# The first gathers of a second edge phase, taken from a table that lacks the last node block

### What does this kernel compute?

```python
n = _ln(_mlp(node_feat, ...)); e = _ln(_mlp(edge_feat, ...))
for s in range(S):
    ce = jnp.concatenate([e, n[senders], n[receivers]], axis=-1)
    e = e + _ln(_mlp(ce, edge_blk_w0[s], ...))
    agg = jax.ops.segment_sum(e, receivers, num_segments=num_nodes)
    cn = jnp.concatenate([n, agg], axis=-1)
    n = n + _ln(_mlp(cn, node_blk_w0[s], ...))
return _mlp(n, dec_w0, dec_b0, dec_w1, dec_b1)
...
agg = msg_sum / jnp.maximum(deg, 1.0)[:, None]      # twice, then layer norms
return agg @ W_l + b + x @ W_r
```

### What does the change do?

For chunks 0 to 3 of phase two the rows are gathered from a second table, `early_tab`, that holds zeros for the last node block and gets the others as they are made. PE adds the last block's rows from `tabn` by six matmuls with one-hots that DVE compares from the sender numbers. The sender numbers of all chunks lie in SBUF from the start (`src_all`). `agg2` is cleared by ACT in 13 pieces within phase one. SP's and DVE's first work for phase two, and the pair keys, stand before the end of phase one in their programs.

```diff
+EARLY = SLOTS
...
                 def gather_deep(c, k, u):
-                    pool.wait_ge(stored, stored_n)
-                    pool.wait_ge(slot(s, "idx_in", u), 16 * k + 16)
-                    wait(pool, used, c - SLOTS + 1)
+                    rows_tab = tab
+                    if p == 1 and c < EARLY:
+                        rows_tab = early_tab
+                        pool.wait_ge(nb["side"], 16 * NB)
+                        pool.wait_ge(PH[0]["rows_in"], NCH + c - SLOTS + 1)
+                    else:
+                        pool.wait_ge(stored, stored_n)
+                        wait(pool, used, c - SLOTS + 1)
+                    pool.wait_ge(st["src_in"], 16)
                     for t in tiles_of(c):
                         nc.gpsimd.indirect_dma_start(
-                            out=g_deep[c % SLOTS][:, t, :], out_offset=None, in_=tab,
-                            in_offset=bass.IndirectOffsetOnAxis(ap=idx_ring[u][:, t:t + 1], axis=0),
+                            out=g_deep[rows_slot(p, c)][:, t, :], out_offset=None, in_=rows_tab,
+                            in_offset=bass.IndirectOffsetOnAxis(ap=src_all[:, c * TILES + t:c * TILES + t + 1], axis=0),
                         ).then_inc(rows_at(s, c)[0], 16)
...
             with pool.Else():
                 edge_phase(0, 0)
-                clear()
                 edge_phase(1, 0)
...
                     act.dma_start(send_tab[1].rearrange("(t p) d -> p t d", p=P)[:, lo:lo + n, :],
                                   tabn[:, 0:n, 0, :]).then_inc(nb["stored"], 16)
+                    if not g and b < NB - 1:
+                        act.dma_start(early_tab.rearrange("(t p) d -> p t d", p=P)[:, lo:lo + n, :],
+                                      tabn[:, 0:n, 0, :]).then_inc(nb["side"], 16)
...
+            def wipe(i):
+                act.wait_ge(nb["kept"], 16 * len(BATCHES))
+                act.wait_ge(nb["stored"], 16 * len(BATCHES))
+                nc.scalar.activation(agg2[:, i * SWEEP:(i + 1) * SWEEP], bc(zero[:, :], [P, SWEEP]),
+                                     ACT.Copy).then_inc(st["pool_set"], 1)
...
+                def late_rows(c):
+
+                    pe.wait_ge(nb["evac"], 2 * NB)
+                    for hf in range(2):
+                        for t in range(TILES_OF[-1]):
+                            i = hf * TILES_OF[-1] + t
+                            pe.wait_ge(early["one_hots"], c * len(early_oh) + i + 1)
+                            mm(ps_pre[1][hf * D:(hf + 1) * D, :], tabn[:, t, 0, :], early_oh[i],
+                               start=False, stop=False).then_inc(early["used"], 1)
...
                     if not g:
                         pe.wait_ge(slot(s, "prw_in", u), 32 * k + 32)
                         pe.wait_ge(s["ohf"], c + 1)
+                        if p == 1 and c < EARLY:
+                            late_rows(c)
...
+            def late_one_hots(c):
+
+                dve.wait_ge(early["rows_in"], 16 * c + 16)
+                for hf in range(2):
+                    for t in range(TILES_OF[-1]):
+                        i = hf * TILES_OF[-1] + t
+                        wait(dve, early["used"], (c - 1) * len(early_oh) + i + 1)
+                        v.tensor_scalar(early_oh[i], early_rows[:, hf * HALF:(hf + 1) * HALF], late_row[:, t:t + 1], None,
+                                        ALU.is_equal).then_inc(early["one_hots"], 1)
+
+            def begin_second(c):
+
+                if c == END + 1:
+                    dve.wait_ge(PH[0]["rows_in"], NCH)
+                    for n in range(DEPTH):
+                        receivers_one_hot(1, n, 0, n)
+                    late_one_hots(0)
+                if c == END + 2:
+                    pair_keys()
...
+                    if not g and 0 < c + 2 < EARLY:
+                        late_one_hots(c + 2)
...
                         (body_a, body_b)[p](c, c // 2, c % 4)
+                        if p == 0:
+                            begin_second(c)
```

More of the change, by code:

```diff
@@ L49 @@
 STEPS = (6, 9)
+WIPE = 2
 SPAN = 13
@@ L72 @@
           [(f"{n}{s}", D, 1) for n in ("nb0_", "ngam", "nbet") for s in range(3)] +
[L73 removed]
+          [("dec_b0", D, 1), ("s_b1", D_SAGE, 1), ("win_row", WROWS, 1), ("late_row", P, TILES_OF[-1])])
 PACKED = sum(c for _, _, c in PIECES)
@@ L104, in build @@
         recv_parts = [dram(f"recv_parts{s}", (NT * P * PARTS, D), bf16) for s in range(2)]
+        early_tab = dram("early_tab", (NT * P, D))
         sage_tab = [dram(f"sage_tab{s}", (NT * P, D_NODE)) for s in range(2)]
@@ L144, in build @@
         enc_w0, nenc_w0, gam_stack, win_row = W["enc_w0"], W["nenc_w0"], W["gam_stack"], W["win_row"]
+        late_row = W["late_row"]
         dec_w0, dec_b0, dec_w1, dec_b1 = W["dec_w0"], W["dec_b0"], W["dec_w1"], W["dec_b1"]
@@ L188, in build @@
         newton_i = sb("newton_i", [P, LANES], i32)
+        src_all = sb("src_all", [P, NCH * TILES], i32)
         idx_ring = [sb(f"idx_ring{u}", [P, TILES], i32) for u in range(DEPTH)]
@@ L209, in build @@
         g_ring, gd_ring, z_enc, z_blk = edge_slots[0:2], edge_slots[2:4], edge_slots[4:8], edge_slots[8:10]
+        early_rows = arena[:, arena_at[0]:arena_at[0] + CHUNK].bitcast(i32)
         attr_ring = [part(HALF, rows=2 * D_EDGE) for u in range(DEPTH)]
@@ L233, in build @@
         iota_all = extra[:, 0:NPAD]
+        early_oh = [extra[:, i * HALF:(i + 1) * HALF] for i in range(2 * TILES_OF[-1])]
         sweep_words = extra[:, NPAD:NPAD + TILES * SWEEP]
@@ L291, in build @@
                               if not n.startswith(("attr", "enc", "e1_out", "blk_zt", "blk_e1")))
-        counting = " e1_in0 e1_in1 src_in keyed lo pair_oh paired cleared halved out0 out1"
+        counting = " e1_in0 e1_in1 keyed lo pair_oh paired cleared halved out0 out1"
         PH = [sems(f"p{p}", (names, block_only + counting, sums, sums)[p]) for p in range(4)]
         edges_done = sem("edges_done")
-        nb = sems("nb", "deg pre h y sq var newton z zt t n tab evac split parts stored kept recv "
+        nb = sems("nb", "deg pre h y sq var newton z zt t n tab evac split parts stored kept side "
                         "dec own x1 x1t x1f rows inverted")
+        early = sems("early", "rows_in one_hots used")
         sg = sems("sg", "in0 in1 in2 weighed even odd zeroed aggd pre h tab x1 rows stored parts own out_ready")
@@ L347, in rows_at, with rows_slot @@
             return s[f"gathered{c % SLOTS}"], 128 * (c // SLOTS) + 16 * len(tiles_of(c))
+        def rows_slot(p, c):
+            return (p * NCH + c) % SLOTS
         def y_bank(i):
@@ L443, in _, with indices @@
             sp.dma_start(dst_em_i, I["dst_em"]).then_inc(st["later_in"], 16)
-            def indices(p, g, c, k, u):
+            def indices(p, c, k, u):
                 s = PH[p]
[L447 to L450, removed]
+                wait(sp, slot(s, "gathered", u), 128 * k)
                 sp.dma_start(idx_ring[u][:, :], I["src_em"][bass.ds(c, 1)].rearrange("a p t -> (a p) t")
                              ).then_inc(slot(s, "idx_in", u), 16)
-                if g and p < 2:
+                if p < 2:
                     wait(sp, slot(s, "gathered_d", u), 128 * k)
@@ L456, in indices @@
                                  ).then_inc(slot(s, "idxd_in", u), 16)
-            for c in range(2):
-                indices(0, 0, c, 0, c)
+            sp.dma_start(src_all[:, :], I["src_all"]).then_inc(st["src_in"], 16)
             sp.wait_ge(st["biases"], 1)
@@ L484, in store_sage, with windows @@
                 sp.dma_start(sage_tab[s].rearrange("(t p) d -> p t d", p=P), src[:, :, :]).then_inc(sg["stored"], 16)
+            def windows(p, c, k, u, blocks):
+                s = PH[p]
+                h0 = sp.value_load(base_i[0:1, bass.ds(2 * c, 1)], min_val=0, max_val=N_NODES - 1)
+                h1 = sp.value_load(base_i[0:1, bass.ds(2 * c + 1, 1)], min_val=0, max_val=N_NODES - 1)
+                sp.wait_ge(st["ready"], 1)
+                sp.wait_ge(st["rows_out"], 16)
+                wait(sp, s["ohf"], c - 1)
+                sp.dma_start(relb_ring[u], rel_dram[bass.ds(c, 1)].to_broadcast([WROWS, CHUNK])
+                             ).then_inc(slot(s, "relb_in", u), 16)
+                wait(sp, s["rows_in"], c - 1)
+                sp.wait_ge(nb["kept"], 16 * (len(BATCHES) + blocks))
+                for h, v in enumerate((h0, h1)):
+                    sp.dma_start(prw_ring[u][:, h, :], recv_parts[p][bass.ds(v * PARTS, WROWS)]
+                                 ).then_inc(slot(s, "prw_in", u), 16)
@@ new lines, in load_e1, with load_early @@
+            def load_e1(c, k, u):
+                wait(sp, PH[1]["blk_pre"], c - 1)
+                sp.dma_start(e1_ring[u], e1_dram[bass.ds(c, 1)].rearrange("a p t -> (a p) t")
+                             ).then_inc(slot(PH[1], "e1_in", u), 16)
+            def load_early(c):
+                wait(sp, early["one_hots"], c * len(early_oh))
```

(100 more changed lines are left out.)

16 lines of the change are left out of this document (3 added, 13 removed).

### Where does the old version spend its time?

The page is one execution under the profiler, slowest core; times in us unless marked ns, Lnnn a source line. Parts: engine busy times, 40 slices in busy tenths (PEclk is TensorE's granted clock), DMA queues, the critical chain, the costliest instruction groups (busy, mean ns, idle before and its releaser), DMA issues. The chain is left out here.

```text
span 2312.0 us, 45226 instructions
## 1 busy us (share of the span) xinstructions
PE 1949.1 (84%) x13462; PEld 1227.7 (53%) x13462; DVE 1558.8 (67%) x6118; ACT 698.4 (30%) x1218; POOL 1554.7 (67%) x1624
## 2 busy tenths in 40 slices
PE   8698899999998998998478787887888788787696
PEld 5465566565565665666244444444444444444366
DVE  5576667676677676577477777777777777777532
ACT  2233333333333333332132232333232233233210
POOL 1677777777777777775477777777777777777100
PEclk9999999999999999999577888788797787788687
DMA  2333333333333333332243444344343433333455
GB/s 62 86 90 79 85 87 89 78 91 86 81 89 84 86 91 78 84 93 64 68 110 99 103 107 101 101 108 105 101 103 103 103 102 103 99 88 80 171 215 217
DMA packets 217677, 229.26 MB, mean 99 GB/s; under 512 B 127597, under 2 KB 138990, under 8 KB 216002
## 3 DMA queue, kind: packets, MB, share of 16 engines
q1 hardware_dynamic: 162226, 171.67, 23.0%
q0 software_dynamic: 51584, 52.93, 12.8%
q10 hardware_dynamic: 3616, 1.69, 0.3%
HBM read 173.71 MB, written 52.41 MB: 98 GB/s over the span
## 5 line engine op out<-in xcount | busy, mean ns | idle before, releaser
L626 POOL DMA_INDIRECT arena<-send_tab,idx_ring x812 | 777.2, 957 | 347.4 <-issue 249.6
L626 POOL DMA_INDIRECT more_slots<-send_tab,idx_ring x800 | 764.4, 956 | 246.9 <-issue 246.0
L813 ACT ACTIVATE arena<-ps_pre,packed 128x512 f32<-128x512 f32 x303 | 208.3, 687 | 899.4 <-PE ps_pre L1102 557.9
L1624 DVE TENSOR_REDUCE var_buf<-arena 128x8 f32<-128x520 f32 x303 | 209.2, 692 | 277.4 <-ACT arena L818 276.8
L1123 PEld LDWEIGHTS ps_seg<-arena 128*64 128x64 f32 x4848 | 293.1, 148 | 188.3 <-issue 180.1
L1060 PE MATMUL ps_y<-w_bd,arena 128*128 128x128 f32 x2424 | 386.3, 307 | 0.0
L1060 PEld LDWEIGHTS ps_y<-w_bd,arena 128*128 128x128 f32 x2424 | 324.8, 208 | 76.8 <-issue 76.8
L1123 PE MATMUL ps_seg<-arena 128*64 128x38 f32 x4848 | 329.4, 240 | 3.9 <-DVE agg L1655 3.9
L1599 DVE TENSOR_SCALAR arena<-arena 128x500 bf16<-128x500 f16 x808 | 285.6, 358 | 33.1 <-PE ps_zt L1042 17.2
L818 ACT ACTIVATE arena<-ps_y 128x512 f32<-128x512 f32 x303 | 181.0, 597 | 413.5 <-PE ps_y L1060 408.9
L1102 PE MATMUL ps_pre<-arena,packed 128*128 128x512 f32 x404 | 268.6, 752 | 3.9 <-ACT arena L824 3.9
(11 more groups left out here) (224 smaller groups left out, 2312.5 us busy)
## 6 DMA issues: line engine op xcount, KB each, us to landing
arena<-rel_dram SPq DMA_DIRECT2D x202, 228.0 KB
arena<-pairs_dram SPq DMA_DIRECT2D x10, 3087.5 KB, 16.4
e_dram<-arena SPq DMA_DIRECT2D x101, 256.0 KB, 2.7
arena<-e_dram SPq DMA_DIRECT2D x101, 256.0 KB
pairs_dram<-arena SPq DMA_DIRECT2D x88, 237.5 KB
arena<-send_tab,idx_ring POOLq DMA_INDIRECT x812
more_slots<-send_tab,idx_ring POOLq DMA_INDIRECT x800
prw_ring<-recv_parts SPq DMA_DIRECT2D x404, 14.2 KB
```

The lines of the kernel that those rows point to most:

```text
L626: nc.gpsimd.indirect_dma_start(out=g_deep[c % SLOTS][:, t, :], out_offset=None, in_=tab, in_offset=bass.IndirectOffsetOnAxis(ap=idx_ring[u ...
L813: nc.scalar.activation(h_buf[i], ps_pre[i][:, :], ACT.Silu, bias=bias).then_inc(h, 1)
L1624: v.tensor_reduce(out=var_buf[:, i * TILES:(i + 1) * TILES], in_=sq_buf[i][:, :, :], axis=AX.X, op=ALU.add).then_inc(done, 1)
```

### How fast was the old version?

| what | value |
|---|---|
| time, median of 3 runs | 2322.93 us (2314.66 to 2324.0) |
| the profiled execution | 2313.9 us, span 2312.0 us, mean granted PE clock 0.884 |
| busy share: PE, DVE, ACT, POOL | 84%, 67%, 30%, 67% |
| stretch 400 to 1060 us (phase one) | PE busy 611.3 us, 526 gathers, PE clock 0.99 |
| stretch 1100 to 1110 and 1110 to 1120 us | PE busy 5.78 and 2.49 us, PE clock 0.50 |
| stretch 1120 to 1130 us | PE busy 0.00 us |
| stretch 1400 to 1600 us (phase two) | PE busy 158.1, POOL busy 151.8 us with 159 gathers, PE clock 0.85 |

### What did the forecast say?

POOL's gathers set the pace. Of 40 us at the border, full buffers, added PE matmuls and DVE's work take most back; chunk 8 starts near 1191 instead of 1203.3 us, 12 us reach the end: 2311 us, range 2299 to 2323.

### What happened to the run time?

The kernel now needs 1.7% less time.

| kernel | median | runs | span of the profiled execution |
|---|---|---|---|
| before | 2320.42 us | 2314.66 to 2324.0 | 2312.0 us |
| after | 2276.52 us | 2275.56 to 2283.76 | 2275.3 us |

The medians differ by 44 us, where 12 had been predicted. The ratio after to before, worked out from all the runs, is 0.9831, 95% interval 0.9808 to 0.9855, which is 34 to 45 us with 39 in the middle. The profiled execution before was a quick one of its kernel, so the two traces differ by 36.7 us only.

What follows compares the result with a forecast made beforehand.

Steps and rivals of the forecast that it cites:

- where the gain sits, and what limits it: Phase border: POOL idles 40.28 us, 40 us could be won; four full row buffers hold chunk 4 until PE used chunk 0.
- DVE's detour: Last node block: one-hots (3 us) and pair keys delay the variance from 1108.36 to near 1114.5, rows from 1116 to 1122.
- the price of an early chunk on PE: Chunks 0 to 3: six added matmuls cost 12.5 us for chunk 0, about 7 us each after; chunks follow at 14 to 17.
- the side parts: Beside the early gathers: sender numbers kept on chip got no value; the wipes moved to ACT cost nothing.
- A small misreading: At the border, POOL's last gather of phase one was said to end at 1082.6 us.

### Why was the prediction wrong?

**The main cause.** The kernel runs at POOL's pace, 1.26 us a gather, in both phases (before the change 526 gathers in 660 us of phase one and 159 in 200 us of phase two; 159 in 200 us after it), so time won for POOL at the border is time won at the end. Gathering the first four chunks of phase two from a table without the last node block filled all but two short stops, of 3.22 and 5.70 us, of POOL's 40 us of idleness there. With the early table alone undone the kernel took 2309.02 us instead of 2276.52: 32.5 of the 44 us (28 of 39 by the ratios). The other 11 to 13 us are the sender numbers kept on chip: as the one change to the kernel before they brought 2307.13 us, ratio 0.9951.

The prediction was 2311 us, range 2299 to 2323, and the kernel took 2276.52 us. It had the place of the gain right and two sizes wrong: what an early chunk costs PE, and what the kept sender numbers are worth.

**Right: where the gain sits, and what limits it.** The prediction said that POOL is the bottleneck, that four full row buffers hold chunk 4 back until PE has used chunk 0, and that what is won by chunk 8 reaches the end. Chunk 8 was gathered 29.9 us earlier and the last tile 33.0 us earlier. With two early chunks instead of four the time was 2293.58 us, about half way.

**Right: DVE's detour.** The prediction had one-hots and pair keys delay the last block's variance from 1108.4 to about 1114.5 us (its own terms, 3 and 4.1 us, would make that 1115.5); it came at 1116.6, and in this trace the last node block began 1.7 us later on PE than before. With the pair keys moved behind the variance the kernel took 2272.41 us and POOL's way from its last gather of phase one to chunk 8 was 5.9 us shorter. This cost is real and was in the sum.

**Wrong: the price of an early chunk on PE.** The prediction put the six added f32 matmuls of a chunk at about 7 us, and so one chunk after the other on PE at 14 to 17 us; that made POOL start chunk 8 at 1191 us. Measured were 3.70 us for the six and 9.5 us for a chunk, and chunk 8 at 1174.0. POOL alone sets that: with the predicted 1135 us for chunk 4 and four chunks at 10.06 us, chunk 8 would have been at 1175. For chunk 0 the six had been put at 12.5 us, at the half clock, and took 6.0 us (1124.93 to 1130.93), with the clock at 0.52 from 1120 to 1130 us. Three things were in it.
- The six were priced from the row of one matmul with 128 weight columns, 1.12 us, as if each ran to its end before the next. With all six sent to the same half of the partitions they took 5.36 us, 0.89 us each: their records, two for each, start 0.43 us apart and are 0.59 us long.
- Three write partitions 0 to 63 and three 64 to 127, and these run side by side: 3.70 us. The Trainium skill says in "TensorE: Matmul & The Clock Gate", in the section Part 3: Packing small matmuls — row/col tiling, that matmuls in different column tiles of the array run concurrently. The trace agrees, with 3.70 us against 5.36 us, a factor of 1.45 for two halves.
- The rest of PE's work for such a chunk was put at 7 to 10 us (14 to 17 less 7). It was 9.5 - 3.7 = 5.8 us in chunks 1 to 3, and 7.3 and 7.4 us in chunks 4 and 5, which have no added matmuls. The clock was at 1.00 in every window from 1130 to 1180 us; in the kernel before it was 0.50 from 1130 to 1150 us, where PE waited for each chunk.

That this step made most of the error was tried: with each of the six done twice a chunk took 14.6 us, POOL stood still before each of chunks 4 to 7, chunk 8 began at 1192.3 us, and the kernel took 2298.09 us. These 21.6 us and the 11 to 13 us of the sender numbers together are about the 34.5 us by which the forecast was too high, though the trace, of the fastest of the four executions, shows only 13.9 of the 21.6 us. The runs bracket the edge: with chunks of 9.5 us, and of 11.1 us when all six went to one half, POOL had no stop before chunks 5 to 7; with 14.6 us it had three, of 2.76, 4.80 and 4.96 us. The prediction had the chunks, at 14 to 17 us, on the wrong side of it.

**Wrong: the side parts at zero.** It gave no value to the sender numbers kept on chip. In the kernel before SP started its DMAs in the order of its program: a store that waited for ACT until 1860.85 us started at 1860.88, the index load behind it only at 1861.29, and POOL idled 3.20 us until 1863.82 where it idles 0.30 else; once more, 3.26 us, at 2038.26. At the border the prediction put the whole stop of 40.28 us down to the table, though the row that it read names the load of the indices: with that load gone the stop was 35.54 us and ended by the table's store, 4.7 us less. These make 4.7 + 2 x 2.9 = 10.5 us. Whether other executions of the kernel before have more such stops is not shown.

**A small misreading.** The prediction let POOL's last gather of phase one end at 1082.6 us. That was the end of the clear of `agg2`, 2.89 us on POOL; the gather ended at 1079.7. It changed nothing in the sum, as the first early gather waited for a row buffer until 1085.58 us.

### What carries over to other kernels?

When one engine works at a steady pace without stops, find each place where it stands still and ask what it could do there with what is already known: rows that lack a small late part can be fetched early, and the part added by an engine with room. Price the added work against the bottleneck's pace, and count the slack that the buffers give: here chunks of 9.5 and 11.1 us against a pace of 10.06 us stopped POOL at none of chunks 5 to 7, and chunks of 14.6 us stopped it at all three, so the edge is worth a careful number. Time matmuls as a group, from the start of the first to the end of the last, and not by one row's length times their number, and keep small loads that the bottleneck needs out of an in-order queue that also waits for stores.

### What did the runs show of the hardware?

- Six f32 matmuls of 128x64 weights and 512 columns at the full clock took 3.70 us when three went to each half of the PSUM partitions and 5.36 us when all went to one, although the three of one half stand together in the program. Twelve, each doubled, took 8.86 us. When all six went to one half, a bf16 matmul that stands behind them in the program has its start at 1145.56 us, before that of their last at 1145.98 us.
- PE's granted clock was 1.00 through all windows from 1130 to 1180 us after the change, with PE busy 17.4 to 18.8 us in each 20, and 0.50 to 0.76 in the same stretch before, with PE busy 10.7 of 20 us in 1130 to 1150 and 15.4 of 20 in 1150 to 1170.
- Gathers near the early chunks were at times longer: 1.16 to 1.25 us for six of them between 1133 and 1156 us where 0.95 is usual, so chunks 4 to 7 took 42.1 us instead of 40.2. Which traffic or engine does it was not tried.
